# A graph, attention and slice kernel: rank additions on GpSimd, both ends reordered, and the last pass's work shared out anew

**Profile.** One profiled execution on the slowest core, in us unless ns is written; L12 is line 12 of the kernel. 1 busy time (PEld: TensorE's weight loads), 2 busy tenths in 40 slices (PEclk: granted clock), 3 DMA queues, 4 the chain that ended last, 5 costly groups with the idle time before them and its releaser, 6 DMA issues.

```text
span 3405.1 us, 43859 instructions
## 1 busy us (share of the span) xinstructions
PE 3179.8 (93%) x13823; PEld 2292.4 (67%) x13823; DVE 2366.6 (70%) x6176; ACT 1185.8 (35%) x2126; POOL 2035.2 (60%) x1759
## 2 busy tenths in 40 slices
PE   6888899999999999989989999998999999999989
PEld 4566666677767777766767776666767676765568
DVE  7998888855445555554588887777777676769951
ACT  3443233333333333333343333333453434322220
POOL 3210277777777777777657777774777777711100
PEclk9999999999999999999999999998999999999999
DMA  3422122222322222232255555555555555422225
GB/s 119 129 86 90 43 38 50 48 50 42 89 39 49 51 50 44 45 89 38 68 134 152 151 142 141 138 147 148 152 157 156 155 155 157 134 73 85 76 92 178
DMA packets 225934, 339.13 MB, mean 100 GB/s; under 512 B 51375, under 2 KB 179507, under 8 KB 225454
## 3 DMA queue, kind: packets, MB, share of 16 engines
q0 software_dynamic: 67840, 119.33, 16.6%
q1 hardware_dynamic: 119950, 162.55, 14.7%
q10 hardware_dynamic: 37920, 54.45, 5.1%
HBM read 248.03 MB, written 87.29 MB: 98 GB/s over the span
## 4 chain that ended last, share of the span: by engine, by line
POOL 46%; PE 21%; issue 16%; DVE 12%; DMA 3%; ACT 2%; DVEq 1%; ACTq 0%; SPq 0%; POOLq 0%
POOL edge_records L832 28%; POOL arena L798 18%; PE bank_e L1815 3%; PE bank_v L1773 3%; PE bank_v L1834 3%; PE bank_v L1921 3%; PE bank_a L1760 2%; PE bank_v L1846 2%; DMA arena<-gather_table,arena 1%; DVE acc L1135 1%; ACT arena L867 1%; PE bank_v L1705 1%; PE bank_a L1656 1%; DVE st L1054 1%; PE bank_v L1835 1%
## 5 line engine op out<-in xcount | busy, mean ns | idle before, releaser
L832 POOL DMA_INDIRECT edge_records<-acc x800 | 971.5, 1214 | 432.9 <-issue 432.9
L798 POOL DMA_INDIRECT arena<-gather_table,arena x880 | 959.7, 1091 | 340.4 <-issue 262.9
L1773 PE MATMUL bank_v<-W_sb,gT 128*125 128x256 f32 x3200 | 733.0, 381 | 5.6 <-ACT gT L867 3.6
L1760 PE MATMUL bank_a<-hT,W_sb 128*128 128x500 f32 (+1 forms) x1664 | 708.7, 574 | 7.9 <-issue 4.7
L1773 PEld LDWEIGHTS bank_v<-W_sb,gT 128*125 128x125 f32 x3200 | 596.8, 189 | 99.3 <-ACT gT L867 6.9
L1760 PEld LDWEIGHTS bank_a<-hT,W_sb 128*128 128x128 f32 x1664 | 317.1, 193 | 314.7 <-issue 294.8
L1815 PE MATMUL bank_e<-arena 128*125 128x260 f32 x1760 | 448.1, 398 | 0.0
L867 ACT ACTIVATE gT<-bank_a,cols 128x500 f32<-128x500 f32 (+1 forms) x416 | 272.4, 661 | 376.8 <-PE bank_a L1760 375.9
L1815 PEld LDWEIGHTS bank_e<-arena 128*125 128x125 f32 x1760 | 317.5, 190 | 44.8 <-issue 1.2
L867 ACT ACTIVATE hT<-bank_a,cols 128x500 f32<-128x500 f32 (+1 forms) x208 | 144.9, 747 | 479.5 <-PE bank_a L1606 437.5
L1209 DVE TENSOR_TENSOR arena<-arena 128x1024 f32<-128x1024 f32 x220 | 268.2, 1219 | 0.0
(11 more groups left out here) (282 smaller groups left out, 4435.4 us busy)
## 6 DMA issues: line engine op xcount, KB each, us to landing
residual<-xs SPq DMA_DIRECT2D x60, 500.0 KB
xs<-residual SPq DMA_DIRECT2D x59, 500.0 KB
arena<-edge_rows ACTq DMA_DIRECT2D x220, 125.0 KB
queries<-qT_out SPq DMA_DIRECT2D x48, 500.0 KB, 3.0
qT_in<-queries ACTq DMA_DIRECT2D x39, 500.0 KB
arena<-gather_table,arena POOLq DMA_INDIRECT x880
edge_records<-acc POOLq DMA_INDIRECT x800
slice_weights<-arena SPq DMA_DIRECT2D x12, 1000.0 KB, 5.0
```

The lines of the kernel that those rows point to most:

```text
L798: e.indirect_dma_start(g_of(j)[:, i, :], None, table_d, bass.IndirectOffsetOnAxis(ap=node[:, TE * j + i:TE * j + i + 1].bitcast(I32), axis ...
L832: e.indirect_dma_start(rec_d, bass.IndirectOffsetOnAxis(ap=pos_i[:, f:f + 1], axis=0), r3[:, f, :], None).then_inc(d_rec, 16)
L1760: o = e.matmul(b[:, 0:n], W[:, k, f * P:(f + 1) * P], hv[:, k, 0:n], start=k == 0, stop=k == KC - 1)
L1773: o = e.matmul(b[0:R, i % 2 * D:(i % 2 + 1) * D], gv[:, f, i * R:(i + 1) * R], W2_sb[:, f * D:(f + 1) * D], start=f == 0, stop=f == FB - 1)
```

**Starting point.**

| what | before |
| --- | --- |
| time, median of 3 runs | 3409.68 us (3404.54 to 3410.88) |
| the profiled execution's own time, and its span | 3406.83 us, 3405.1 us |
| TensorE busy, share of the span | 3179.8 us, 93% |
| VectorE busy | 2366.6 us, 70% |
| ScalarE busy | 1185.8 us, 35% |
| GpSimd busy | 2035.2 us, 60% |
| granted TensorE clock, mean | 0.982 |

**Reference program.**

```python
xn = _layernorm(x, axis=-1)
x = x + gnn(xn, edge_index, edge_weight) + mix(xn)   # mix: DEPTH = 4 layers
xs = _layernorm(x, axis=-1)
# the slice layer, HF = 8 heads of G = 64 slices, D = 64
x_mid, fx_mid = xs @ W_x + b_x, xs @ W_fx + b_fx     # split in 8 heads
slice_weights = softmax((x_mid @ W_slice + b_slice) / temp, axis=-1)
slice_norm = slice_weights.sum(axis=2)
slice_token = einsum('bhnc,bhng->bhgc', fx_mid, slice_weights) / (slice_norm[..., None] + 1e-05)
out_slice = attention(slice_token)                   # W_q, W_k, W_v
out_x = einsum('bhgc,bhng->bhnc', out_slice, slice_weights)
return x + out_x @ W_out + b_out
```

**Patch.** Ranks: the sum of each sort step's ranks is formed by GpSimd, in two buffers by turns. Start: input transposes come ahead of the key transposes, two groups' statistics are taken together, some input loads are issued by ScalarE's queue, the store of bias parts and of blank records comes later, and TensorE runs 16 and 32 matmuls whose result nobody reads. Last pass: `join`'s division and addition and the subtraction of the logits' maximum go to GpSimd, the slice bias is added by VectorE from rows in SBUF, the transposes become a stage of their own (`slice_t`) a group ahead, `join` runs two groups ahead, and the third group's residual has a buffer of its own. `b_out` goes through `eighth3` matmuls into the output matrix, so that GpSimd's addition of it in `join` is gone. The tokens' scaling is split into a part ahead of the matmuls and one after. The diff, cut to its core:

```diff
--- before.py
+++ after.py
@@ -146,8 +147,8 @@
 
     slots = []
     for s in range(2, NGR):
+        turn("ek_t", 0, s - 2)
         put(1.05, "x_t", s)
-        turn("ek_t", 0, s - 2)
         context(0, s - 2)
         slots.append(now())
         turn("h1_t", 0, s - 1)
@@ -245,6 +246,7 @@
         if k <= NB + 2:
             blocks.append(((k + 0.5) * apart, ("edge_half", k)))
     beside.append((added - 13.0, ("join", 0)))
+    beside.append((added - 3.5, ("slice_t", 0)))
     beside.append((added - 3.5, ("join", 1)))
     order, at = [], 0.0
     for (item, us), free in zip(stages, spare):
@@ -263,14 +265,19 @@
         at += us
     order += [item for _, item in beside]
 
+
+    order.append(("slice_t", 1))
     for s in range(NGR + 1):
         if s < NGR:
             order.append(("slice_logits", s))
         if 2 <= s + 1 < NGR:
-            order.append(("join", s + 1))
+            order.append(("slice_t", s + 1))
+        if s + 2 < NGR:
+            order.append(("join", s + 2))
         if s >= 1:
             order.append(("slice_sums", s - 1))
         if s < NGR:
+            order.append(("slice_exp", s))
             order.append(("slice_norm", s))
     order.append(("tokens",))
     for s in range(NGR):
@@ -821,6 +829,14 @@
                     b3 = blank.rearrange("p (n k) -> p n k", k=3)
                     e.iota(b3[:, :, 0].bitcast(I32), [[1, SLOTS]], base=0, channel_multiplier=(N - SLOTS) // (P - 1))
                     e.memset(b3[:, :, 1], -1.0).then_inc(blank_set, 1)
+                elif stage == "sort" and FIRST_COUNT <= at[0] < FIRST_COUNT + NTRIO:
+                    b = at[0] - FIRST_COUNT
+                    e.wait_ge(rank_set, b + 1)
+                    if b:
+                        e.wait_ge(rank_added, b)
+                        e.tensor_tensor(rank, rank, rank_of(b), ALU.add).then_inc(rank_added, 1)
+                    else:
+                        e.tensor_copy(rank, rank_of(b)).then_inc(rank_added, 1)
                 elif stage == "sort" and at[0] == COUNT_STEP:
                     e.iota(thr, [[HB, TJ]], base=0, channel_multiplier=HB * TJ, allow_small_or_imprecise_dtypes=True)\
                         .then_inc(thr_set, 1)
@@ -835,11 +851,21 @@
 
                     s, = at
                     t0, nt = groups[s]
-                    x1 = accv[:, t0 * ROW:(t0 + nt) * ROW].rearrange("p (t n) -> p t n", n=ROW)[:, :, 0:D]
-                    if s == 0:
-                        e.wait_ge(d_b2, 16 * (DEPTH + 1))
-                    e.wait_ge(h1_set, nth(DEPTH, s))
-                    e.tensor_tensor(x1, x1, bc(b2_rows[:, :].unsqueeze(1), [R, nt, D]), ALU.add).then_inc(x1_set, 1)
+                    a = accv[:, t0 * ROW:(t0 + nt) * ROW].rearrange("p (t n) -> p t n", n=ROW)
+                    f = a[:, :, 0:HG * DG].rearrange("p t (h o) -> p t h o", h=HG)
+                    gr = grs[:, t0 * HG:(t0 + nt) * HG].rearrange("p (t h) -> p t h", h=HG)
+                    x1 = a[:, :, 0:D]
+                    e.wait_ge(gr_set, 1)
+                    step(e.tensor_tensor(f, f, bc(gr.unsqueeze(3), [R, nt, HG, DG]), ALU.mult))
+                    e.wait_ge(*x_loaded(DEPTH + 1, s))
+                    e.tensor_tensor(x1, x1, tiles_of(x_of(DEPTH + 1, s), s), ALU.add).then_inc(join_set, 1)
+                elif stage == "slice_exp":
+                    s, = at
+                    sa = sws[s % 2][:, 0:tiles(s) * SL].rearrange("p (h g) -> p h g", g=G)
+                    mx = gsts[s % 2][:, 0:tiles(s) * HF]
+                    e.wait_ge(mx_set, s + 1)
+                    e.tensor_tensor(sa, sa, bc(mx.unsqueeze(2), [R, tiles(s) * HF, G]), ALU.subtract)\
+                        .then_inc(sub_set, 1)
                 elif stage == "records":
...
@@ -1002,11 +1038,13 @@
                     e.wait_ge(w_relu, j + 1)
                     e.activation(g_of(j)[:, :, HG * DG:ROW], sc_of(j).rearrange("p (t h) -> p t h", h=HG), ACT.Exp,
                                  scale=-1.0 / 20.0).then_inc(w_exp, 1)
-                elif stage == "slice_logits":
+                elif stage == "slice_t":
+                    s, = at
+                    transposed(n, h3T_of(s), tiles(s))
+                elif stage == "slice_exp":
                     s, = at
                     o = sws[s % 2][:, 0:tiles(s) * SL]
-                    transposed(n, hT1, tiles(s))
-                    e.wait_ge(v_done, v_end("slice_logits", s))
+                    e.wait_ge(sub_set, s + 1)
                     e.activation(o, o, ACT.Exp).then_inc(sw_exp, 1)
                 elif stage == "slice_sums":
                     s, = at
@@ -1125,25 +1163,32 @@
 
                     step(e.tensor_scalar(weight, mod, 32512.5, -32257.5, ALU.mult, ALU.add))
                     step(e.tensor_tensor(weight, weight, mod, ALU.mult))
-                    e.memset(rank, 0.0)
-                    e.memset(offs, 0.0)
                     step(e.tensor_scalar(weight, weight, 1.0, None, ALU.add))
                 elif FIRST_COUNT <= k < FIRST_COUNT + NTRIO:
                     b = k - FIRST_COUNT
-                    step(e.scalar_tensor_tensor(oh, trio, float(b), weight, ALU.is_equal, ALU.mult))
+                    if b == 0:
+
+                        e.wait_ge(d_bsl, 16)
+
+                    of = rank_of(b)
+                    if b >= 2:
+                        e.wait_ge(rank_added, b - 1)
+                    step(e.scalar_tensor_tensor(of, trio, float(b), weight, ALU.is_equal, ALU.mult))
                     for q in range(PARTS):
-                        o = e.tensor_tensor_scan(by_part(cum)[:, q, :], by_part(oh)[:, q, :], by_part(oh)[:, q, :], 0.0,
+                        o = e.tensor_tensor_scan(by_part(cum)[:, q, :], by_part(of)[:, q, :], by_part(of)[:, q, :], 0.0,
                                                  ALU.add, ALU.bypass)
                     step(o)
                     e.tensor_copy(cnt3.rearrange("p (q b) -> p q b", q=PARTS)[:, :, b], by_part(cum)[:, :, PART - 1])
-                    step(e.scalar_tensor_tensor(oh, trio, float(b), cum, ALU.is_equal, ALU.mult))
-                    step(e.tensor_tensor(rank, rank, oh, ALU.add))
+                    e.scalar_tensor_tensor(of, trio, float(b), cum, ALU.is_equal, ALU.mult).then_inc(rank_set, 1)
+                    e.wait_ge(rank_set, b + 1)
                 elif FIRST_COUNT + NTRIO <= k < FIRST_COUNT + NTRIO + 3:
 
                     m = k - FIRST_COUNT - NTRIO
                     c3 = cnts.rearrange("p (q b k) -> p q b k", q=PARTS, k=3)[:, :, :, m]
                     ci = trios[:, 0:PARTS * NTRIO]
                     if m == 0:
+                        e.wait_ge(rank_added, NTRIO)
+                        e.memset(offs, 0.0)
                         step(e.tensor_copy(pos_i, rank))
                     step(e.tensor_copy(ci, cnt3))
                     for a in (field, pos_i), (ci, ci):
@@ -1496,29 +1541,28 @@
                     s, = at
                     t0, nt = groups[s]
                     a = accv[:, t0 * ROW:(t0 + nt) * ROW].rearrange("p (t n) -> p t n", n=ROW)
-                    gr = grs[:, 0:nt * HG].rearrange("p (t h) -> p t h", h=HG)
+                    x1 = a[:, :, 0:D]
                     if s == 0:
                         e.wait_ge(e_done[1], NB)
-                    step(e.reciprocal(gr, a[:, :, HG * DG:ROW]))
-                    f = a[:, :, 0:HG * DG].rearrange("p t (h o) -> p t h o", h=HG)
-                    step(e.tensor_tensor(f, f, bc(gr.unsqueeze(3), [R, nt, HG, DG]), ALU.mult))
-                    x1 = a[:, :, 0:D]
-                    e.wait_ge(*x_loaded(DEPTH + 1, s))
-                    e.tensor_tensor(x1, x1, tiles_of(x_of(DEPTH + 1, s), s), ALU.add).then_inc(join_set, 1)
+                        e.reciprocal(grs.rearrange("p (t h) -> p t h", h=HG),
+                                     accv[:, 0:NT * ROW].rearrange("p (t n) -> p t n", n=ROW)[:, :, HG * DG:ROW])\
+                            .then_inc(gr_set, 1)
                     e.wait_ge(join_set, s + 1)
                     moments(x1, nt, st)
                     step(scale(nt, st))
-                    apply(x1, by_tile(h3[s % 3][:, :]), nt).then_inc(h1_set, 1)
+                    apply(x1, by_tile(h3_of(s)), nt).then_inc(h1_set, 1)
                 elif stage == "slice_logits":
                     s, = at
-                    sa = sws[s % 2][:, 0:tiles(s) * SL].rearrange("p (h g) -> p h g", g=G)
+                    if s == 0:
+                        e.wait_ge(d_wls_in, 32)
                     for i in range(tiles(s)):
                         b = full(n + i)
-                        bv = b[0:R, :].rearrange("p (h g) -> p h g", g=G)
+                        to = sws[s % 2][:, i * SL:(i + 1) * SL]
                         mx = gsts[s % 2][:, i * HF:(i + 1) * HF]
-                        step(e.tensor_reduce(mx, bv, AX.X, ALU.max))
-                        e.tensor_tensor(sa[:, i * HF:(i + 1) * HF, :], bv, bc(mx.unsqueeze(2), [R, HF, G]),
```

(105 more changed lines are left out.)

51 lines of the change are left out of this document (21 added, 30 removed).

**Forecast.** It took VectorE to bound the start and TensorE the last pass, with VectorE just under it. Start 12, last pass 16, entry and token chain 3 us: 31 us off 3409.7, given as 3378.5 us, range 3362 to 3392.

**Outcome.** The kernel now needs 0.98% more time.

The kernel became slower: 3445.38 us (median of 9 runs) against 3409.62 us (median of 10), a ratio of 1.0098 with a 95% interval of 1.0088 to 1.0109. The profiled execution took 3437.85 us, its span is 3436.1 us.

What follows compares the result with a forecast made beforehand.

Steps and rivals of the forecast that it cites:

- The start is bounded by VectorE, and 17 us of rank additions off it give 12 us: Start: VectorE busy 80.9 of 85 us; 17 rank additions of 0.99 us leave it, counted as 12 us gained.
- The first 30 us come to nothing: Kernel's beginning: gain from the second DMA queue and loss to the 48 warming matmuls cancel, zero.
- VectorE falls to about 16 us a group; the period falls to 18.4 us, as the bias matmul's 0.35 us for each tile is saved: Last pass: TensorE stays the limit, period falls from 19.8 us, VectorE from about 18.6; 16 us counted as gain.
- GpSimd's 9 us of 18.4 fit: Last pass: GpSimd's two 1024-element passes and one of 2048 per group take 9 us, within the 18.4 us period.
- The strongest way to end slower: Last pass: mutual slowing or a doubled broadcast subtraction, and nothing from the start: about 3430 us; chance of slower 0.03.
- Entry and token chain give 3 us: Entry to the last pass and the shorter token chain: together 3 us gained.
- the output stretch, which was to stay: Output stretch, after the last pass's logits: claimed unchanged, no gain counted.

**Why the prediction was wrong.**

It forecast 3378.5 us, faster by 31 us; the kernel became 36 us slower. The main cause is that the last pass got two loops per group of four tiles, one of 22.0 us and one of 21.6, where TensorE had needed 19.84. In the first, GpSimd's three long operations held VectorE's short ones. In the other, ScalarE's exponential stood behind the evictions of the transposed weights. With GpSimd's joins begun later the time was 1.0080 of before and the period 21.6 us, with the exponential put ahead 1.0063 and 22.0 us. The change itself has 1.0098 and 22.2 us. Only with both edits did they fall clearly, to 0.9961 and 18.7 us.

- *The start is bounded by VectorE, and 17 us of rank additions off it give 12 us.* Right, and the whole start's part came out in size too. The start's part alone made the kernel 12.3 us faster (3387.8 against 3400.1 us on one chip); with the additions back on VectorE 3.4 us of it were left, so that the additions themselves are worth about 9.
- *The first 30 us come to nothing.* Roughly right: the matmuls that follow began 2.5 us earlier (29.12 instead of 31.59 us). Four of the first projections' matmuls took 1.16 us instead of 2.12, with the unread matmuls ahead of them; the profile grants the full clock there in both kernels, so why they were slow before is not shown.
- *VectorE falls to about 16 us a group; the period falls to 18.4 us, as the bias matmul's 0.35 us for each tile is saved.* This is the step that failed. The count of VectorE's work was right, but its durations were taken from a last pass in which GpSimd was busy for 4.7 of 50 us. Three operations on four elements took 1.96, 1.83 and 2.33 us instead of 0.17, each ending with GpSimd's, so VectorE's group became 22 us, and VectorE, not TensorE, set the period. A period of 18.7 us came only with both edits, and even then the time was that of the start's part alone (0.9961 of before in both cases), so that no gain of the last pass as a whole is shown.
- *GpSimd's 9 us of 18.4 fit.* Its own time was even shorter (means of 3.48, 1.81 and 2.26 us, 7.6 in all). That it fits said nothing on what it does to VectorE. Useless GpSimd work of 8.9 us a group, added to the kernel before right behind each group's logits, cost 76 us, though nobody waited for it (3476.4 against 3400.1 us).
- *The strongest way to end slower: GpSimd and VectorE slow each other, the chain outgrows the period by 2 us in 13 groups.* It named the mechanism and nearly the size: the period grew by 2.3 us. (26 us on top of 3409.7 would be 3436 us; it wrote about 3430.) Its chance, 0.03 for slower, was the error. In the last pass of the kernel before, GpSimd's one operation, 2.3 us a group, met almost only VectorE's reductions and operations out of PSUM, and only one multiplication was held (2.90 us instead of 2.29, at 3047.66 us). But elsewhere that trace did show it: in the layers a `tensor_scalar` of the same scale chain on four elements took up to 0.60 us instead of 0.17, each long one ending with an operation of GpSimd's, and at 55 us a cast of eight elements took 2.34 us instead of 0.22.
- *The order of the exponential* was not considered. The diff shows it: `slice_exp` stands behind `slice_sums`, while the exponential had been a part of `slice_logits`. With nothing held, VectorE would have waited for it: in the run with the joins later 3.0 us a group.
- *Entry and token chain give 3 us.* Wrong. The entry took 10 us more (29.7 instead of 19.7 us). VectorE first waited 4.45 us for GpSimd's join of the first group; then three steps of its chain were held by the joins that follow, 5.9 us in all. The held steps are not the whole cause: with both edits none of them is held, and the entry still took 28.7 us, as GpSimd's joins and VectorE's chains then take turns. The token chain took 28.1 us from its transposes to the first output instead of 26.9, and the output stretch, which was to stay, grew by 1.7 us.
- TensorE was also granted less clock where it had waited: 0.84 of its full speed in the mean between 3000 and 3050 us, where it was busy for 29.2 us instead of 46.1 (0.97 in the kernel before). The last group's 16 sums' matmuls, after an idle 4.8 us instead of 1.6, took 6.14 us instead of 3.72.
- Two of its sums are slightly off, without weight: 31 us off 3409.7 is 3378.7, and 50 times 0.35 is 17.5 us.

The Trainium skill, page "SBUF — State Buffer", section "Who interferes with whom", has a rule for this: GpSimd's SBUF ports are VectorE's second pair, and this pair is an exclusive lock. A VectorE instruction with two SBUF inputs contends with a GpSimd instruction that reads SBUF, and so does a copy, cast or `tensor_scalar` in a two-port mode; who issues first keeps the pair for the whole instruction, and the other blocks fully. `tensor_reduce`, and other instructions with one SBUF input outside those modes, do not contend. The trace agrees in each form that met GpSimd: two SBUF inputs on 1024 elements took 2.64 us instead of 1.17, `tensor_scalar` on four elements 1.96 instead of 0.17, while statistics kept 0.41 us, reductions of 2048 elements 2.28 and operations out of PSUM 0.68.

**What to carry to other kernels.**

Work moved from VectorE to GpSimd is paid for by VectorE wherever the two run at once: ask not only whether GpSimd has room, but which of VectorE's operations will stand beside its long ones. A chain of dependent short operations is the worst neighbour, as each GpSimd operation can catch one of them for its full rest. Look in the trace before, in every stage, for short operations that are now and then several times their usual length. Ask too who must wait for the moved work where a stage begins: here the entry lost 10 us. And when a stage is split in two, compare the new place of each half on every engine, ScalarE too, with the old one: two loops of equal length hide each other, and undoing either alone shows almost nothing.

**What the runs showed of the hardware.**

- A VectorE operation on four elements a row took up to 2.33 us, ten times and more its 0.17 us, and got through unheld when it fell between two GpSimd operations (L1108 at 3171.43 us).
- The holding seems to go both ways: GpSimd's subtractions on 1000 elements took 2.36 us in the mean where VectorE's two-input operations alternated with them, and an addition on as many 1.85 us right after (a different operation, so this comparison alone does not prove it).
- GpSimd's price depends on the operands: in a full group, 1024 elements a row took 1.90 us with one operand broadcast along the row and 2.37 us with two full ones; 2048 with one broadcast took 3.62 us.
